# Packing the high neighbour slots of a quantile graph layer: 36 gather columns in seven groups instead of 43 in eight

## The chip, the cores and the metric

One Trainium2 chip, eight cores. Each core computes one graph of a batch of eight, on its own and without talking to the others. The time is the device time of the slowest core, in microseconds; the kernel before was timed in three runs.

## The reference

Per graph: 1024 nodes, 64 channels, a symmetric 0/1 adjacency with about four neighbours a node (at most 16 in these inputs), all nodes masked in.

```python
h = maximum(layernorm(x), 0)
# dilate: a node with m > 10 neighbours has every ceil(m/2)-th of them removed, both ways
valid = adj_d > 0                       # with the node itself
# per node and channel, over its valid neighbours' h, sorted:
agg = 0.25*quantile(0.25) + 0.5*quantile(0.5) + 0.25*quantile(0.75)   # linear interpolation
y = relu((h + agg) @ W1 + b1) @ W2 + b2
out = x + y
```

## The kernel before

**Order.** The 1024 nodes are sorted by degree and cut into eight tiles of 128. The tiles form six classes with as many neighbour slots as their largest degree needs: `CLASSES = (first tile, tiles, slots)`: class 0 is tile 0 with 14 slots, class 1 tile 1 with 7, class 2 tiles 2 and 3 with 5, class 3 tile 4 with 4, class 4 tiles 5 and 6 with 3, class 5 tile 7 with 2.

**Stages.** ScalarE turns adjacency rows into signs, TensorE folds them, VectorE reads up to eight neighbours of each node out of the folded words. Degrees are counted into places; one-hot matrices (`next_onehot` on VectorE, the last tile's on ScalarE) and TensorE move the records into the sorted order. The neighbours of tile 0 are listed separately and fully (`list_top`), with the removals of the dilation; `list_sorted` applies the removals to all tiles and writes `kept` (a mask) and `lists`.

**Gather.** For each tile and slot, one column: 128 nodes whose rows of h are to be fetched. TensorE first broadcasts a column's keys to all partitions (`broadcast_row`, four columns to a bank; ScalarE copies it to `key_row`), or the keys go through DRAM: SP writes `turned`, and reads it back as `class_rows`, and so also `place_row`. Then an engine compares them with each partition's eight node keys into one-hots (`next_gather_hot`, VectorE; five of eight tiles of group 1 on ScalarE), and TensorE multiplies: 8 tiles x 3 bf16 parts = 24 matmuls of 128x64 a column (`gather`, line 1562). There are four one-hot buffers. ScalarE copies the result into the sort's wires (`take_gathered`), one column at a time with the mask as its scale for groups 0 to 5, the two groups of class 0 whole. `GROUPS` names (class, first slot, last slot) of eight groups: 4, 6, 6, 4, 7, 2, 7 and 7 columns.

**Sort, sums, layers.** VectorE sorts the wires of each class by a network of max and min (`sort_layer`, lines 1018 and 1026), in the order 3, 4, 2, 1, 5, 0; a class's first layer waits until all its groups are evacuated. Weighted sums: classes 3 and 4 on POOL (`weighed`), the others on TensorE against scaled diagonals that ScalarE writes (`weight_matrices`), with three ranks of class 0 on VectorE. Then the two layers on batches [3, 4], [1, 2], [5], [0] (`hidden_layer`, `last_layer`, `take_part`, `subtract_part`), and a matmul against `unplace` one-hots that puts the nodes back into their order; six of these eight tiles are made by ScalarE in two passes of 1024 columns (`unplace_tiles`, lines 1387 and 1391), two by VectorE. `keep_busy` issues matmuls without use.

**What sets the order.** Every engine's program is written out by hand in a fixed order, and each runs it in that order; semaphores alone hold them together. SP's queue does all transfers: turned rows, `class_rows` of classes 2, 1 (this after gather 1) and 5, then `place_row` after the first late bank of rows has been copied (`rows_out`), then the weights, last the output. A graph whose degrees don't fit raises a flag (`read_flags`, `decide`), and then a slow general path runs instead.

## Time and profile before

| what | value |
|---|---|
| runs, median (lowest to highest) | 104.5 us (103.78 to 105.7) |
| profiled execution | 102.72 us |
| its span on core 2, the slowest | 101.0 us |
| spans of all cores | 98.1 to 101.0 us |
| TensorE matmuls busy, weight loads busy | 84.2 us (83%), 70.3 us (70%) |
| VectorE busy | 77.3 us (77%), 296 instructions |
| ScalarE busy | 64.0 us (63%), 150 instructions |
| POOL busy | 21.4 us (21%) |
| chain that ended last | TensorE 43%, ScalarE 19%, DMA 18%, VectorE 10% |

How to read it: busy time is the union of an engine's instructions, averaged over stages with different limits. The first 18 us are the adjacency's load. A matmul's duration includes its run through the array, so neighbouring ones overlap; start to start is what one costs. All times of the timelines are from the start of the span of core 2 unless another core is named.

### The profile page before, as it was taken

The page shows a single profiled execution, that of the slowest core. Times are in us where ns is not written, and L with a number is a line of the kernel's source. Part 1 is how long each engine was busy: PE and PEld are TensorE (multiplying, and loading weights), DVE is VectorE, ACT ScalarE, POOL GpSimd, SP SyncE. Part 2 cuts the span into 40 slices and gives each one's busy share as a digit, 9 for nine tenths or more (in the row PEclk, how much of TensorE's full clock was granted, in tenths as well). Part 3 has the DMA queues.
Part 4 walks back from the last instruction along what each step waited for, and adds up shares of the span by engine and source line. Part 5 has one row for each costly group of instructions (what it writes and reads, how often), then busy time and mean ns, then how long its engine had stood idle before and what let it go on. Part 6 is the DMA issues. An engine that isn't in the chain of part 4 may idle for free.

```text
span 101.0 us, 4153 instructions; the slowest of 8 cores (98.1 to 101.0 us)
## 1 busy us (share of the span) xinstructions
PE 84.2 (83%) x1740; PEld 70.3 (70%) x1740; DVE 77.3 (77%) x296; ACT 64.0 (63%) x150; POOL 21.4 (21%) x76
## 2 busy tenths in 40 slices
PE   0191897588999999999999999929999999999900
PEld 0170354254568999999999988728999987788900
DVE  1594089899989989999599999999955999930320
ACT  5026788609448999829739999983818693684000
POOL 7995694530000000000631920000000000000000
PEclk9999679999999999999999999996799999999996
DMA  2999999200000520006450000000000000000030
GB/s 41 219 248 292 318 315 361 79 0 3 6 0 14 109 69 6 0 6 71 95 97 0 6 0 6 6 0 0 0 6 0 6 0 0 0 10 0 6 106 17
DMA packets 2931, 6.37 MB, mean 63 GB/s; under 512 B 796, under 2 KB 1372, under 8 KB 2908
## 3 DMA queue, kind: packets, MB, share of 16 engines
q1 hardware_dynamic: 2908, 6.05, 23.0%
q8 instruction: 16, 0.26, 1.0%
q14 instruction: 7, 0.06, 0.2%
HBM read 5.51 MB, written 0.54 MB: 60 GB/s over the span
## 4 chain that ended last, share of the span: by engine, by line
PE 43%; ACT 19%; DMA 18%; DVE 10%; SPq 4%; issue 1%; DVEq 0%; ACTq 0%
DMA adj_in_sb<-in_adj 13%; PE ps L1562 9%; PE ps L1673 5%; DMA place_row<-turned_rows 5%; PE ps L1593 4%; ACT signs L1391 4%; SPq L555 4%; ACT arena L1349 4%; PE ps L1487 4%; PE ps L1641 3%; PE ps L1522 3%; ACT diag L1361 3%; DVE adj_in_sb L862 2%; PE ps L1501 2%; ACT off_place L1387 2%; ACT off_row L1387 2%
## 5 line engine op out<-in xcount | busy, mean ns | idle before, releaser
L1562 PE MATMUL ps<-h_parts,adj_in_sb 128*128 128x64 bf16 x576 | 19.4, 197 | 0.0
L1562 PEld LDWEIGHTS ps<-h_parts,adj_in_sb 128*128 128x128 f16 x576 | 18.8, 101 | 0.6 <-DVE adj_in_sb L862 0.5
L1018 DVE TENSOR_TENSOR arena<-arena 128x256 f32<-128x256 f32 (+5 forms) x45 | 14.2, 337 | 3.0 <-ACT arena L1353 2.2
L1562 PE MATMUL ps<-h_parts,gather_hot 128*128 128x64 bf16 x456 | 14.0, 193 | 0.0
L1562 PEld LDWEIGHTS ps<-h_parts,gather_hot 128*128 128x128 f16 x456 | 13.6, 98 | 0.2 <-issue 0.2
L1256 ACT ACTIVATE signs<-adj_in_sb,below 128x1024 f16<-128x1024 f32 x8 | 9.2, 1148 | 7.1 <-DMA adj_in_sb<-in_adj 7.0
L1026 DVE TENSOR_TENSOR arena<-arena 128x256 f32<-128x256 f32 (+5 forms) x42 | 13.6, 340 | 0.0
L1472 PE MATMUL ps<-eyes,ones_h 128*128 128x256 f16 x53 | 9.2, 328 | 4.6 <-POOL key_rows L621 4.6
L1472 PEld LDWEIGHTS ps<-eyes,ones_h 128*128 128x128 f16 x53 | 5.9, 120 | 7.1 <-POOL key_rows L621 4.6
L709 POOL TENSOR_TENSOR weighed<-arena,wgt 128x64 f32<-128x64 f32 (+1 forms) x8 | 2.6, 361 | 31.3 <-DVE wgt L996 27.5
L1361 ACT ACTIVATE diag<-ident,wgt 128x128 f32<-128x128 f32 x27 | 8.3, 395 | 0.0
L862 DVE TENSOR_SCALAR gather_hot<-class_rows,node_key 128x896 f16<-128x896 f16 (+1 forms) x16 | 6.1, 450 | 1.2 <-DMA class_rows<-turned_rows 1.2
L1375 ACT ACTIVATE y_parts<-ps 128x192 bf16<-128x192 f32 (+1 forms) x9 | 2.6, 294 | 6.1 <-PE ps L1641 3.7
L1349 ACT ACTIVATE arena<-ps,kept 128x64 f32<-128x64 f32 x29 | 6.4, 318 | 0.0
L862 DVE TENSOR_SCALAR adj_in_sb<-key_row,node_key 128x896 f16<-128x896 f16 x16 | 6.1, 456 | 0.0
L1522 PE MATMUL ps<-h_parts,onehot 128*128 128x64 bf16 x192 | 5.9, 193 | 0.0
L1522 PEld LDWEIGHTS ps<-h_parts,onehot 128*128 128x128 f16 x192 | 5.7, 98 | 0.1
L1673 PE MATMUL ps<-y_parts,signs 128*128 128x64 bf16 x168 | 5.7, 193 | 0.0
L1387 ACT ACTIVATE off_place<-place_row,place_key 128x1024 f16<-128x1024 f16 x4 | 4.6, 1150 | 1.8 <-DMA place_row<-turned_rows 1.8
L1673 PEld LDWEIGHTS ps<-y_parts,signs 128*128 128x128 f16 x168 | 5.3, 98 | 0.5 <-issue 0.3
L1462 PE MATMUL ps<-key_rows,ones_h 2*128 2x512 f16 x4 | 1.5, 384 | 4.2 <-ACT signs L1256 4.2
L1593 PE MATMUL ps<-diag,arena 128*64 128x128 f32 x40 | 5.0, 273 | 0.0
(214 smaller groups left out, 161.8 us busy)
## 6 DMA issues: line engine op xcount, KB each, us to landing
adj_in_sb<-in_adj SPq DMA_DIRECT2D x8, 512.0 KB, 10.1
class_rows<-turned_rows SPq DMA_DIRECT2D x1, 416.0 KB, 5.2
x_sb<-in_x SPq DMA_DIRECT2D x1, 256.0 KB, 2.9
table<-h_sb SPq DMA_DIRECT2D x1, 256.0 KB, 7.0
place_row<-turned_rows SPq DMA_DIRECT2D x1, 256.0 KB, 5.1
out<-yb SPq DMA_DIRECT2D x2, 128.0 KB, 2.8
class_rows<-turned_rows SPq DMA_DIRECT2D x1, 224.0 KB, 5.5
class_rows<-turned_rows SPq DMA_DIRECT2D x1, 64.0 KB, 5.3
```

What stands on the lines that cost most here:

```text
L862: note(nc.vector.tensor_scalar(like_keys(g, hot_buffers[g % HOT_BUFFERS][:, t, 0:n * P]), keys_of(g), node_key[:, t:t + 1], None, ALU.is_e ...
L1018: firsts.append(larger and note(nc.vector.tensor_tensor(exchange_at(k, m, c, larger), exchange_at(k, m, c, first), exchange_at(k, m, c, se ...
L1026: last = note(nc.vector.tensor_tensor(exchange_at(k, m, c, smaller), exchange_at(k, m, c, first), exchange_at(k, m, c, second), ALU.min), ...
L1256: act.activation(signs[:, t, :], adj_in_sb[:, t, :], ACT.Sign, bias=below[:, 0:1], accum_out=acc[:, t:t + 1]).then_inc(signed, 1)
L1349: last = act.activation(wires(k)[:, s, t, :], gathered_ps[bank_of[g]][:, j, :], ACT.Copy, scale=kept[:, r0 + t, s:s + 1])
L1361: last = act.activation(diag[:, diag_no(k, t, r), :], ident[:, :], ACT.Copy, scale=wgt[:, r0 + t, r:r + 1])
L1387: act.activation(off_row[i][:, :], place_row[:, :], ACT.Abs, bias=place_key[:, r:r + 1], scale=-1.0).then_inc(off_row_ready, 1)
L1472: nc.tensor.matmul(busy_ps[bank], ones_h[:, :], eyes[:, 0:2, :], start=True, stop=True)
L1522: last = nc.tensor.matmul(own_ps[stage][:, r, :], onehot[:, t, r * P:(r + 1) * P], h_parts[:, t, part, :], start=(t, part) == (0, 0), stop ...
L1562: last = nc.tensor.matmul(gathered_ps[bank_of[g]][:, j, :], hot[:, t, j * P:(j + 1) * P], h_parts[:, t, part, :], start=(t, j, part) == (0 ...
L1593: last = nc.tensor.matmul(into, G[:, where[i], t, :], diag[:, diag_no(k, t, i), :], start=False, stop=i == ranks - 1, skip_group_check=True)
L1673: last = nc.tensor.matmul(out_ps[half][:, t, :], unplace[:, r, node * P:(node + 1) * P], y_parts[:, r, part, :], start=(n, t, r, part) == ...
```

## The change

The high slots of a tile are needed by few of its nodes: as nodes are sorted by degree, by the first ones. Now a column need not be one slot of 128 nodes. Group 3 (`PACKED`) has four columns put together from pieces: slot 7 of the first 96 nodes of tile 0 beside slot 9 of its first 32; slot 8 of 64 nodes beside slot 4 of 64 nodes of tile 3; slot 2 of tile 6 beside slot 1 of tile 7; slot 6 of tile 1, and beside it slots 10 to 13 of the first 8 nodes of tile 0. The groups have 4, 5, 5, 4, 5, 6 and 7 columns. Limits of the flag follow: `caps` per piece, and for tile 0 a mask `over_slots` over its list.

ScalarE copies the packed group piece by piece to partition 0 on, without a mask (the keys are broadcast from `kept_keys`, masked already); the four small pieces go to `small` and from there by four transfers into the wires, and the sort of class 0 waits for them. POOL clears the wires that pieces fill in part. Class 4's sort now waits for group 3 too, as do those of classes 1, 2, 5 and 0.

`placed_rows` of groups 2, 4 and 5 replace `class_rows`; group 4's are two transfers and wait for the first own rows moved, not for gather 1. ScalarE makes a 384-column piece of the one-hot of tile 6. VectorE makes half of group 0's one-hots ahead of the top list, the other half and group 1's within its steps; the list's second eight maxima are written as integers. The sort of class 3 comes after group 3's one-hots. ScalarE's order changes: the first late row bank before the own rows, one unplace tile before and one after the packed group.

```diff
@@ -105,8 +105,30 @@
     NK = len(CLASSES)
     TOP = 0
-    GROUPS = [(3, 0, 4), (4, 0, 3), (2, 0, 3), (2, 3, 5), (1, 0, 7), (5, 0, 2), (0, 0, 7), (0, 7, 14)]
-    EARLY = 6
+    PACKED = 3
+    GROUPS = [[(3, 0, s) for s in range(4)],
+              [(4, 0, s) for s in range(3)] + [(4, 1, s) for s in range(2)],
+              [(2, 0, s) for s in range(5)],
+              [None] * 4,
+              [(2, 1, s) for s in range(4)] + [(5, 0, 0)],
+              [(1, 0, s) for s in range(6)],
+              [(0, 0, s) for s in range(7)]]
+    BLOCKS = [(0, 0, 96, 0, 0, 7), (0, 96, 32, 0, 0, 9), (1, 0, 64, 0, 0, 8), (1, 64, 64, 2, 1, 4),
+              (2, 0, 64, 4, 1, 2), (2, 64, 64, 5, 0, 1), (3, 0, 64, 1, 0, 6)]
+    SMALL_COLUMN, SMALL_AT, SMALL_ROWS, SMALL_SLOTS = 3, 64, 8, [10, 11, 12, 13]
+    UNUSED = (3, 96, 32)
+    def slots_at(k, t):
+        whole = {s for group in GROUPS for c in group if c and c[:2] == (k, t) for s in [c[2]]}
+        steps = [(rows, s + 1) for _, _, rows, k2, t2, s in BLOCKS if (k2, t2) == (k, t)]
+        if k == TOP:
+            steps.append((SMALL_ROWS, SMALL_SLOTS[-1] + 1))
+        return [(P, len(whole))] + sorted(steps, key=lambda step: -step[0])
...
@@ -560,13 +572,15 @@
             sp.wait_ge(rows_out, 2)
             sp.dma_start(turned_rows, turned[:, :]).then_inc(turned_stored, 16)
             sp.wait_ge(turned_stored, 16)
-            for k, r in ROW_TILES.items():
-                if k == 1:
-                    sp.wait_ge(gathered_sum, 2)
-                n = (CLASSES[k][1] - 1) * SHORT + CLASSES[k][2]
-                sp.dma_start(class_rows[k][:, 0:n, :].rearrange("p r m -> p (r m)"),
-                             turned_rows[r * SHORT:r * SHORT + n, :].rearrange("r m -> (r m)").partition_broadcast(P)
-                             ).then_inc(rows_in[k], 16)
+            for g, pieces in PLACED_ROWS.items():
+                if g == 4:
+                    sp.wait_ge(own_moved, 1)
+                at = 0
+                for r, n in pieces:
+                    sp.dma_start(placed_rows[g][:, at:at + n, :].rearrange("p r m -> p (r m)"),
+                                 turned_rows[r:r + n, :].rearrange("r m -> (r m)").partition_broadcast(P)
+                                 ).then_inc(rows_in[g], 16)
+                    at += n
             sp.wait_ge(rows_out, LATE + 1)
             sp.dma_start(place_row[:, :],
                          turned_rows[T * SHORT:T * SHORT + T, :].rearrange("r m -> (r m)").partition_broadcast(P)
@@ -575,6 +589,10 @@
             sp.dma_start(b1s[:, :], b1.rearrange("(h a) -> h a", a=1)).then_inc(weights_in, 16)
             sp.dma_start(w2s[:, :], W2).then_inc(weights_in, 16)
             sp.dma_start(b2s[:, :], b2.rearrange("(a c) -> a c", a=1)).then_inc(weights_in, 16)
+            sp.wait_ge(small_out, 1)
+            for i, slot in enumerate(SMALL_SLOTS):
+                sp.dma_start(wires(TOP)[0:SMALL_ROWS, slot, 0, :],
+                             small[i * SMALL_ROWS:(i + 1) * SMALL_ROWS, :]).then_inc(small_in, 16)
             general = general_taken(sp)
             for half in range(2):
...
@@ -877,23 +901,24 @@
                 dve.wait_ge(top_folded, 1)
                 step(nc.vector.max(top_words[:, 0:8], top_fold_ps))
-                step(nc.vector.match_replace(fold_rest[:, :], top_words[:, 0:8], top_fold_ps, 0.0))
-                step(nc.vector.max(top_words[:, 8:16], fold_rest[:, :]))
+                rest_made = note(nc.vector.match_replace(fold_rest[:, :], top_words[:, 0:8], top_fold_ps, 0.0))
+                note(nc.vector.tensor_copy(top_int[:, 0:8], top_words[:, 0:8]))
+                dve.wait_ge(*rest_made)
                 shape = [P, FOLD, LIST]
-                note(nc.vector.tensor_scalar(mask_steps[:, :], skip_step[:, :], srec[:, 0, R_MASK:R_MASK + 1], None,
-                                             ALU.mult))
-                step(nc.vector.tensor_copy(top_int[:, :], top_words[:, :]))
+                fill = next_gather_hot
+                step(nc.vector.max(top_int[:, 8:16], fold_rest[:, :]), lambda: note(nc.vector.tensor_scalar(
+                    mask_steps[:, :], skip_step[:, :], srec[:, 0, R_MASK:R_MASK + 1], None, ALU.mult)))
                 note(nc.vector.tensor_scalar(top_key[:, :], top_int[:, :], N - 1, None, ALU.bitwise_and))
                 step(nc.vector.tensor_tensor(top_bits[:, :, :], top_int[:, :].unsqueeze(1).to_broadcast(shape),
-                                             bit_masks[:, :].unsqueeze(2).to_broadcast(shape), ALU.bitwise_and))
+                                             bit_masks[:, :].unsqueeze(2).to_broadcast(shape), ALU.bitwise_and), fill)
                 step(nc.vector.tensor_tensor(top_nodes[:, :, :], top_key[:, :].unsqueeze(1).to_broadcast(shape),
-                                             fold_at[:, :].unsqueeze(2).to_broadcast(shape), ALU.add))
+                                             fold_at[:, :].unsqueeze(2).to_broadcast(shape), ALU.add), fill)
                 cand0 = top_cand[:, 0, :].rearrange("p (q e) -> p q e", q=FOLD)
                 step(nc.vector.scalar_tensor_tensor(cand0, top_bits[:, :, :], 0.0, top_nodes[:, :, :],
-                                                    ALU.is_gt, ALU.mult))
+                                                    ALU.is_gt, ALU.mult), fill)
                 own = srec[:, 0, R_OWN:R_OWN + 1]
                 step(nc.vector.scalar_tensor_tensor(top_cand[:, 1, :], top_cand[:, 0, :], own, top_cand[:, 0, :],
-                                                    ALU.not_equal, ALU.mult))
+                                                    ALU.not_equal, ALU.mult), fill)
                 L0, L1, L2, L3, L4, L5 = [top_list[:, i, :] for i in range(6)]
                 fill = early_gather_hot
                 step(nc.vector.max(L0[:, 0:8], top_cand[:, 1, :]), fill)
...
@@ -1221,7 +1255,8 @@
             cast_places()
             while made["onehot"] < len(VECTOR_ONEHOTS):
                 next_onehot()
-            gather_hot_through(0)
+            while made["gather_hot"] < T // 2:
+                next_gather_hot()
             dve.wait_ge(srec_in, 2)
             list_top()
             list_sorted()
@@ -1229,14 +1264,16 @@
             mark_present()
             count_present()
             gather_hot_through(2)
-            sort_together([(3, 0)], {0: [quantile_places], 1: [rank_distances]})
+            quantile_places()
+            rank_distances()
             gather_hot_through(3)
+            sort_together([(3, 0)])
             rank_weights()
             gather_hot_through(4)
             sort_together([(4, 0)])
             gather_hot_through(5)
             read_flags()
-            gather_hot_through(7)
+            gather_hot_through(6)
             sort_together([(2, 0)])
             sort_together([(1, 0)], {2: [decide]})
             for r in UNPLACE_BY_VECTOR:
...
                 act.wait_ge(gathered_sum, g + 1)
-                if g < EARLY:
-                    for j in range(n):
-                        _, t, s = pe_cols[a + j]
-                        last = act.activation(wires(k)[:, s, t, :], gathered_ps[bank_of[g]][:, j, :], ACT.Copy,
-                                              scale=kept[:, r0 + t, s:s + 1])
+                gathered = gathered_ps[bank_of[g]]
+                if g == PACKED:
+                    act.wait_ge(arena_clear, 1 + len([b for b in BLOCKS if b[3] != TOP]))
+                    a = SMALL_AT
+                    act.activation(small[:, :], gathered[a:a + 32, SMALL_COLUMN, :], ACT.Copy).then_inc(small_out, 1)
+                    for j, a, rows_, k, t, slot in sorted(BLOCKS, key=lambda b: b[3] == TOP):
+                        last = act.activation(wires(k)[0:rows_, slot, t, :], gathered[a:a + rows_, j, :], ACT.Copy)
+                elif g in MASKED:
+                    for j, (k, t, slot) in enumerate(GROUPS[g]):
+                        r = CLASSES[k][0] + t
+                        last = act.activation(wires(k)[:, slot, t, :], gathered[:, j, :], ACT.Copy,
+                                              scale=kept[:, r, slot:slot + 1])
                 else:
-                    flat = wires(k).rearrange("p s t c -> p (s t) c")
-                    last = act.activation(flat[:, s0 * nt:s0 * nt + n, :], gathered_ps[bank_of[g]][:, 0:n, :], ACT.Copy)
+                    k = GROUPS[g][0][0]
+                    n = columns[g]
+                    last = act.activation(wires(k)[:, 0:n, 0, :], gathered[:, 0:n, :], ACT.Copy)
                 last.then_inc(evacuated[g], 1)
             def weight_matrices(k):
...
@@ -1399,33 +1447,33 @@
             act.wait_ge(kept_ready, 1)
             take_gathered(0)
+            rows(LATE, LATE + 1)
             take_own(1)
+            take_gathered(1)
             act.wait_ge(dist_ready, 1)
             act.activation(dist[:, :, :, :], dist[:, :, :, :], ACT.Abs).then_inc(tent_step, 1)
             act.wait_ge(tent_step, 1)
             for q in range(3):
                 last = act.activation(tent[:, :, q, :], dist[:, :, q, :], ACT.Relu, bias=share3[:, q:q + 1], scale=-1.0)
             last.then_inc(tents_ready, 1)
-            take_gathered(1)
-            rows(LATE, LATE + 2)
-            rows(LATE + 2, len(ROW_BANKS))
             take_gathered(2)
-            unplace_tiles(0)
+            rows(LATE + 1, len(ROW_BANKS))
+            unplace_tiles(0, 1)
             take_gathered(3)
+            unplace_tiles(1, 1)
+            take_gathered(4)
             act.wait_ge(weights_ready, 1)
             weight_matrices(2)
-            take_gathered(4)
             take_gathered(5)
             act.wait_ge(weights_in, 64)
             sums_of(0)
             unplace_tiles(2)
             hidden_of(0)
             take_part(0, 0)
-            take_gathered(6)
             weight_matrices(1)
             take_part(0, 1)
             take_part(0, 2)
-            take_gathered(7)
+            take_gathered(6)
             weight_matrices(5)
             unplace_tiles(4, 1)
             sums_of(1)
...
@@ -1537,23 +1587,33 @@
                     nc.tensor.matmul(turned_ps[i % 2][SHORT * T:(SHORT + 1) * T, :], place_h[:, :], ident_h[:, :],
                                      start=True, stop=True, skip_group_check=True).then_inc(rows_ready, 1)
                     return
+                def broadcast(keys, r, slot, column, first, places):
+                    return nc.tensor.matmul(row_ps[i % 2][:, column, first:first + places],
+                                            keys[:, r, slot:slot + 1].to_broadcast([P, P]), ident_h[:, 0:places],
+                                            start=True, stop=True, skip_group_check=True)
+                if what == PACKED:
+                    for column, first, places, k, t, slot in BLOCKS:
+                        broadcast(kept_keys, CLASSES[k][0] + t, slot, column, first, places)
+                    for j, slot in enumerate(SMALL_SLOTS):
+                        broadcast(kept_keys, 0, slot, SMALL_COLUMN, SMALL_AT + j * SMALL_ROWS, SMALL_ROWS)
+                    broadcast(kept_keys, 0, SMALL_SLOTS[-1], *UNUSED).then_inc(rows_ready, 1)
+                    return
                 for j in range(n):
-                    k, t, s = pe_cols[a + j]
-                    keys = keys_h if k in EARLY_CLASSES else kept_keys
-                    column = keys[:, CLASSES[k][0] + t, s:s + 1]
-                    last = nc.tensor.matmul(row_ps[i % 2][:, j, :], column.to_broadcast([P, P]),
-                                            ident_h[:, :], start=True, stop=True)
+                    k, t, slot = GROUPS[what][a + j]
+                    last = broadcast(keys_h if what in EARLY_KEYS else kept_keys, CLASSES[k][0] + t, slot, j, 0, P)
                 last.then_inc(rows_ready, 1)
             def gather(g, meanwhile=None):
-                a, n = group_cols[g]
+                n = columns[g]
                 hot = hot_buffers[g % HOT_BUFFERS]
                 if g >= len(GATHER_BANKS):
                     pe.wait_ge(evacuated[g - len(GATHER_BANKS)], 1)
                 for t in range(T):
                     if t >= T - SCALAR_HOTS.get(g, 0):
-                        pe.wait_ge(scalar_hot_ready, 2 + scalar_hots_before[g] + t - (T - SCALAR_HOTS[g]) + 1)
+                        pe.wait_ge(scalar_hot_ready, 3 + scalar_hots_before[g] + t - (T - SCALAR_HOTS[g]) + 1)
                     else:
                         before = max([0] + [hots_through[h] for h in VECTOR_HOT_GROUPS if h < g])
...
@@ -1728,15 +1788,15 @@
                 nc.tensor.matmul(all_ps, ones_f[0:TOPS, :], spread[0:TOPS, :, :], start=True, stop=True).then_inc(told, 1)
             move_own(1, [tell] + [lambda: None] * 4)
-            gather(1)
             def late_row(i):
                 if i == 0:
                     pe.wait_ge(late_keys_ready, 1)
                 broadcast_row(LATE + i)
-            gather(2, {1 + 2 * i: lambda i=i: late_row(i) for i in range(len(ROW_BANKS) - LATE)})
-            gather(3)
+            gather(1, {5: lambda: late_row(0)})
+            gather(2)
+            gather(3, {1: lambda: late_row(1), 4: lambda: late_row(2)})
             gather(4)
             sum_class(3)
```

## Rows read from the trace of the kernel before

**Rows 1.** Spans and mean granted TensorE clock of the cores

```profile
core 1: 98.8 us, clock 0.995
core 2: 101.0 us, clock 0.958
core 3: 100.9 us, clock 0.959
...
core 6: 99.8 us, clock 0.997
```

**Rows 2.** Timeline of TensorE, core 2: start, us, instruction, count, [idle before]

```profile
31.08 2.96 PE L1562 MATMUL ps<-h_parts,gather_hot 128*128 128x64 bf16 x96
...
39.93 4.36 PE L1562 MATMUL ps<-h_parts,gather_hot 128*128 128x64 bf16 x144
...
67.93 0.20 PE L1639 MATMUL ps<-b_parts,ones_h 3*128 3x64 bf16 x1 [1.77 <-ACT layers_sb L1397]
...
69.69 2.45 PE L1562 MATMUL ps<-h_parts,adj_in_sb 128*128 128x64 bf16 x42
...
75.98 0.43 PE L1588 MATMUL ps<-ident,h_own 128*64 128x128 f32 x2
...
89.63 0.43 PE L1603 MATMUL ps<-ident,h_own 128*64 128x128 f32 x2
```

**Rows 3.** Windows of core 2, TensorE: stretch, length, busy (count), granted clock, DMA

```profile
70.00:72.00 2.00, 2.00 (x42) 0.50 0.00 0
```

**Rows 4.** Timeline of TensorE, core 6, ahead of the last layer

```profile
68.12 0.20 PE L1639 MATMUL ps<-b_parts,ones_h 3*128 3x64 bf16 x1 [1.25 <-ACT layers_sb L1397]
```

**Rows 5.** Timeline of VectorE, core 2

```profile
40.73 2.72 DVE L862 TENSOR_SCALAR adj_in_sb<-class_rows,node_key 128x768 f16<-128x768 f16 x8
...
53.04 0.41 DVE L1018 TENSOR_TENSOR arena<-arena 128x256 f32<-128x256 f32 x1
...
55.03 2.76 DVE L862 TENSOR_SCALAR gather_hot<-class_rows,node_key 128x256 f16<-128x256 f16 x8
...
58.41 5.72 DVE L862 TENSOR_SCALAR adj_in_sb<-key_row,node_key 128x896 f16<-128x896 f16 x15
64.06 0.41 DVE L1018 TENSOR_TENSOR arena<-arena 128x256 f32<-128x256 f32 x1
...
76.76 0.62 DVE L1018 TENSOR_TENSOR arena<-arena 128x448 f32<-128x448 f32 x1 [2.16 <-ACT arena L1353]
...
87.75 0.55 DVE L1026 TENSOR_TENSOR arena<-arena 128x192 f32<-128x192 f32 x2
```

**Rows 6.** Timeline of ScalarE, core 2

```profile
24.68 0.61 ACT L1292 ACTIVATE onehot<-off_place,ones_f 128x384 f16<-128x384 f16 x1
...
42.12 0.30 ACT L1315 ACTIVATE h_own<-ps 128x64 f32<-128x64 f32 x1
42.22 0.31 ACT L1316 ACTIVATE arena<-ps 128x64 f32<-128x64 f32 x1
...
53.09 1.15 ACT L1387 ACTIVATE off_place<-place_row,place_key 128x1024 f16<-128x1024 f16 x1 [1.79 <-DMA place_row<-turned_rows]
...
58.05 3.03 ACT L1361 ACTIVATE diag<-ident,wgt 128x128 f32<-128x128 f32 x10
60.97 1.93 ACT L1349 ACTIVATE arena<-ps,kept 128x64 f32<-128x64 f32 x9
...
63.11 1.18 ACT L1387 ACTIVATE off_place<-place_row,place_key 128x1024 f16<-128x1024 f16 x1
...
67.27 0.60 ACT L1397 ACTIVATE layers_sb<-ps,b1s 128x384 f32<-128x384 f32 x1
```

**Rows 7.** The chain that ended last, core 2: start, us, what

```profile
47.89 5.11 DMA place_row<-turned_rows
```

**Rows 8.** Timeline of POOL, core 2, weighing class 4

```profile
55.24 1.60 POOL L709 TENSOR_TENSOR weighed<-arena,wgt 128x128 f32<-128x128 f32 x4 [3.82 <-DVE arena L1026]
```

**Rows 9.** Timeline of TensorE, core 1, before the first fold

```profile
10.76 0.60 PE L1462 MATMUL ps<-key_rows,ones_h 2*128 2x512 f16 x1 [2.52 <-ACT signs L1256]
```

123 lines of the change are left out of this document (67 added, 56 removed).

## The prediction, made before the changed kernel was run

> **What bounds the kernel now.** I began with the cores. Cores 2 and 3 ended last, with the lowest granted clock; core 6 kept its clock and still ended 1.2 us before core 2 [rows 1]. So the end hangs on work and, to a smaller part, on the clock. The timeline of TensorE on core 2 then shows dense work from 31.08 to 95 us with one hole worth naming: 1.77 us ahead of the last layer of batch 0, where it waits for the hidden layer from ScalarE [rows 2]. After it 42 gather matmuls took 2.45 us; by the step from 96 matmuls in 2.96 us to 144 in 4.36 us one costs 29.2 ns, so 42 should take 1.2. The granted clock was 0.50 just then, the 1.2 GHz level [rows 3]. Core 6 idled 1.25 us at that place and kept its clock, 0.997 over the whole span [rows 1, 4]. Behind the last gather TensorE runs 13.65 us (75.98 to 89.63) to the sum of class 0, and from there 11.37 us to the end of the span (101.0) [rows 1, 2].
>
> VectorE's timeline shows the second limit. The sort of class 0 starts at 76.76 after a wait of 2.16 for ScalarE's copy, and its last smaller halves start at 87.75, just ahead of 89.63 [rows 5]. So both engines arrive there together, with TensorE later by about 1 us. The number that decides is the end of the last gather; VectorE may gain at most what it has waited.
>
> **The sum**, in the clock of core 2; each step starts where its last wait ends.
>
> Columns: 43 become 36, so 7 x 24 = 168 matmuls go, at 29.2 ns 4.9 us of TensorE [rows 2]. Eight VectorE one-hots go and most others become narrower. A 768-wide one costs (2.72 - 0.42)/7 = 0.33 us, an 896-wide one 5.72/15 = 0.38 [rows 5]; I take 0.30 for 640.
>
> Front: ScalarE makes one 384-wide one-hot more, two passes of 0.61 [rows 6], before it takes the records. Between nothing (VectorE is spared one) and 1.2 us, I take 0.1 at the first gather, since a pass of the kind starts about 0.5 behind the last and fills a wait of ScalarE for TensorE. The list steps lose a cast and gain four 512-wide one-hots that fill the gaps between dependent steps; I take 0.1 more, bound 0 to 4 x 0.4. Gather 1 then starts at 40.1 instead of 39.93. The fuller copy of kept keys and the mask over the slots replace instructions of the same kind: nothing. The memsets added on VectorE and POOL stand in the load phase, where both wait for input; nothing, and at most 1 us on POOL, whose products TensorE needs only at 31.
>
> Gathers: 1 has 120 matmuls (3.5) and one bank of rows (0.4, twelve narrow broadcasts): 44.0. Gather 2: 47.5. Gather 3, the packed one, 2.8 plus two banks: 50.7. Gather 4: 54.2; sum of class 3: 54.6.
>
> ScalarE, meanwhile: the last row bank at 50.0, then one unplace tile, two passes of 1.04 (four took 63.11 to 67.27) [rows 6], to 52.2. Its transfer of place_row is now released at 43.7 by the first late bank, not at 47.89, and with 5.11 us [rows 7] lands at 48.9; the wait of 1.79 that ScalarE had goes. Only then does it copy the packed group, eight unmasked copies. Neighbouring unmasked 64-wide copies start 0.10 apart (42.12, 42.22), masked ones 9 in 1.93, 0.21 apart, and one alone takes 0.3 [rows 6]. I take 0.11, as these have no mask either: group 3 is evacuated at 53.15.
>
> A new wait hangs on that. Class 4 now has a slot in the packed group, so its sort waits for this copy, and the one-hots of group 5 stand behind that sort on VectorE. The sort takes 1.99 (53.04 to 55.03) [rows 5]: 55.15, first one-hot ready at 55.6. TensorE was free at 54.6: **a new hole of about 1.0 us**. Gather 5 (144): 59.8, sum of class 4 60.4, gather 6 from 60.5.
>
> ScalarE takes gather 5 (six masked, 1.3) by 61.1 and the sums by 61.5, then two unplace tiles (4.16) and the hidden layer (0.5) [rows 6]: 66.2. TensorE has done hidden layer 0 and five tiles of gather 6 at 64.5: **the second hole is 1.7 us**, as now. Last layer 1.4, three tiles 1.8: 69.5. The second subtraction, now behind the gather, waits for seven weight matrices on ScalarE (2.1, as ten take 3.03 [rows 6]): 70.35. With 13.65 the sum of class 0 starts at 84.0 instead of 89.63.
>
> VectorE: group 5's 768-wide one-hots run beside POOL's weighing; there eight 256-wide ones took 2.76 us, more than two thirds of what eight 768-wide ones needed without [rows 5, 8], so I add 1.1: 58.9. Group 6 to 62.3, sorts of classes 2, 1, 5 with the two unplace tiles 10.5 (64.06 to 74.6): 72.8. Class 0 takes 11.1 to its larger halves: 83.9 [rows 5]. So it meets TensorE to 0.1 us, and no more is to be had from gathers alone. The four small transfers of the high slots are issued near 52 and have 20 us.
>
> End without a fall of the clock: 101.0 - 5.65 = 95.35. A fall after the second hole costs what it cost now: last gather matmuls and last layer, about 1.65 us (1.25 for the 42 alone, 2.45 less 1.2, and a third of that around them) [rows 2, 3]: 97.0. Cores whose first steps come later, like core 6, stand 0.9 behind: 96.3 and 97.9. The slowest of eight cores I put at 97.4, against 101.0. The profiled execution took 102.72 for its 101.0; so it becomes 99.1, 3.5% less. The three timed runs had a median of 104.5, 1.8 above that execution; by the same ratio **100.8 us**.
>
> Why a fall stands in the forecast: the two cores whose mean clock is near 0.958, 2 and 3, both lost it at this hole of 1.77, core 6 with 1.25 did not, and the new hole is as long as the longer one on every core, so that the slowest of eight will hardly be spared [rows 1, 2, 4]. Length alone does not decide: an idle of 2.52 us near 10.8 left core 1 at a mean of 0.995 [rows 1, 9]. The Trainium skill's page "TensorE: Matmul & The Clock Gate" (What's actually happening) says the gate samples activity freely, without regard to when a kernel starts, so the same hole may or may not cost. By that, some cores would fall and others not; the trace agrees, core 2 falling after 1.77 us and core 1 not after 2.52.
>
> **Rivals.**
> - *Forecast*, 0.54; own range 99.5 to 102.4.
> - *No fall on the slowest core*, 0.12. For: core 1 kept the clock over a longer idle early on. Against: cores 2 and 3 at this very place. 96.3, so 104.5 x 98.0/102.7 = 99.7.
> - *The packed copies are slow*, 0.16: narrow pieces that cross partitions cost as masked ones, 0.21, or do not overlap, 0.3 each. Then the first hole is 1.8 to 2.5 us, and a second fall of 1.65 joins it: 97.4 + 0.8 + 1.65 = 99.9, 103.4; with 0.3 each, 104.1. The Trainium skill's page "ScalarE: Activation LUTs" (Rules for kernel authors) budgets some 0.3 us for each activation beside its elements, which speaks for this side; rows 6 show 0.10 between starts.
> - *The front is longer*, 0.10: the four one-hots and the two passes all lie on the list's chain, up to 2.6 us. 97.4 + 1.4 = 98.8 in the middle, 102.2; at worst 103.5.
> - *Slower*, 0.07: place_row is late. Its transfer now follows three others of turned rows on SP's queue (group 4 in two pieces, group 5) released near 36. If transfers run one after another at 5.2 us, it lands at 56.7; the unplace tile and the packed copies behind it end at 59.8, and from there VectorE's serial work needs 42.2 us to the end: 102.0, with the late cores 102.9, 106.4 us. It decides from a landing at 55.7 (evacuation 58.8, span 101.0). For: a queue is shared, and ScalarE did wait for this transfer. Against: 5.11 us came with weight loads behind it [rows 7].
> - *It does not do what it says*, 0.01: a graph overflows the smaller slots and the general path runs, far over 1 ms (64 rounds of 128 matmuls of 512 columns). The degrees of the eight graphs, sorted and held against the new limits, overflow nowhere.
>
> **The range**: 98.9 (no fall, and the hidden layer's hole half gone) to 103.4 (slow copies), which leaves out the slower case and the tails. Faster by over 2% (below 102.4) 0.72: nearly all of the first two and a third of copies and front. Within 2%: 0.21. Slower: 0.07. Two per cent is about what this kernel's runs, 103.78 to 105.7, can tell from no change.
>
> **What would show it.** Right: gather matmuls 864 instead of 1032; a hole ahead of gather 5 of about 1 us whose releaser is VectorE's one-hot; a hole of 1.7 ahead of the last layer; no wait of ScalarE for place_row; class 0's sort starting near 72.8 with no wait before it. Wrong: packed copies starting over 0.2 apart; ScalarE idle at an unplace tile; TensorE waiting ahead of the sum of class 0, which would say that VectorE is the bound; or the clock at 0.50 twice on the slowest core.

## Result and the profile after

The changed kernel takes **105.62 us** (median of 6 runs, 104.64 to 107.22) against 104.44 us for the kernel before (6 runs, 103.27 to 105.7): ratio 1.031, 95% interval 1.017 to 1.045. It is slower, by 1.7 to 4.5%, where 3.5% faster was forecast (100.8 us); the range ended at 103.4. Ratios here and below leave out executions in which one die (four of the eight cores) ran slower as a whole, medians and ranges hold them too, so a ratio is not the quotient of two medians. The profiled execution took 106.19 us; its cores, and beside them [rows 1]:

```profile
core: us from the first to the last instruction, mean granted TensorE clock
core 2: 104.5 us, clock 0.941
core 4: 99.9 us, clock 0.970
core 6: 102.2 us, clock 0.961
core 7: 101.8 us, clock 0.955
```

TensorE does issue fewer gather matmuls, 864 (480 + 384) and not 1,032. The time went into where it stands still. TensorE's timeline of core 2 (start, duration, line, operation, tiles, count, idle time before it and what ended it), to be read beside [rows 2]:

```profile
40.46 2.79 PE L1622 MATMUL ps<-h_parts,gather_hot 128*128 128x64 bf16 x90
43.43 1.00 PE L1622 MATMUL ps<-h_parts,gather_hot 128*128 128x64 bf16 x29
46.91 0.20 PE L1622 MATMUL ps<-h_parts,gather_hot 128*128 128x64 bf16 x1 [2.47 <-issue]
46.95 5.91 PE L1622 MATMUL ps<-h_parts,adj_in_sb 128*128 128x64 bf16 x144
...
55.19 3.66 PE L1622 MATMUL ps<-h_parts,gather_hot 128*128 128x64 bf16 x120
...
61.34 5.91 PE L1622 MATMUL ps<-h_parts,gather_hot 128*128 128x64 bf16 x144 [2.13 <-DVE gather_hot L885]
...
73.65 0.20 PE L1699 MATMUL ps<-b_parts,ones_h 3*128 3x64 bf16 x1 [1.59 <-ACT layers_sb L1445]
...
75.04 3.46 PE L1622 MATMUL ps<-h_parts,adj_in_sb 128*128 128x64 bf16 x63
...
92.93 0.43 PE L1663 MATMUL ps<-ident,h_own 128*64 128x128 f32 x2
```

Three idle times, and behind each a stretch whose matmuls cost more than before: 144 in 5.91 us behind the first two, where [rows 2] have 4.36 for 144, and 63 in 3.46 us behind the third. The kernel before had the last of the three alone. The same stretches by window (busy time of each engine, then the granted clock under PEclk, and what the DMA engines moved):

```profile
core 2: us, PE busy (x) PEld busy (x) DVE busy (x) ACT busy (x) POOL busy (x), PEclk, DMA share, GB/s
44.50:46.50 2.00, 0.00 (x0) 0.00 (x0) 2.00 (x9) 0.76 (x6) 0.00 (x0) 1.00 0.17 52
47.00:52.50 5.50, 5.50 (x139) 5.50 (x140) 4.75 (x17) 2.68 (x11) 2.07 (x6) 0.69 0.19 49
61.40:67.00 5.60, 5.60 (x142) 5.60 (x142) 5.57 (x15) 3.39 (x13) 3.13 (x7) 0.70 0.01 3
75.10:78.30 3.20, 3.20 (x64) 3.20 (x63) 3.08 (x12) 2.37 (x8) 0.00 (x0) 0.51 0.02 5
```

Full speed is 2.4 GHz (1.00), the lower of the two levels 1.2 GHz (0.50). So the clock was at the lower level for a part of the second and third stretch and for nearly all of the last. The first hole is of another kind than the rest: "issue" means that no engine and no transfer that the kernel waits on released it. It stands ahead of the last matmul of gather 1, whose neighbours need the same one-hot. On the eight cores it is 0.43 to 2.47 us, and on cores 0, 4 and 7 another of 0.68 to 0.95 us follows in gather 2; the kernel before has none of 0.4 us or more in its gathers.

The second hole is the one that was forecast, longer. VectorE and then ScalarE on core 2:

```profile
49.99 3.07 DVE L885 TENSOR_SCALAR gather_hot<-placed_rows,node_key 128x640 f16<-128x640 f16 x8
58.78 0.42 DVE L1045 TENSOR_TENSOR arena<-arena 128x256 f32<-128x256 f32 x1 [5.73 <-ACT arena L1392]
...
60.78 4.20 DVE L885 TENSOR_SCALAR gather_hot<-placed_rows,node_key 128x768 f16<-128x768 f16 x8
...
80.35 0.62 DVE L1045 TENSOR_TENSOR arena<-arena 128x448 f32<-128x448 f32 x1 [1.67 <-ACT arena L1401]
```

```profile
54.73 1.14 ACT L1435 ACTIVATE off_place<-place_row,place_key 128x1024 f16<-128x1024 f16 x1
55.90 1.15 ACT L1439 ACTIVATE signs<-off_place,ones_f 128x1024 f16<-128x1024 f16 x1
57.07 0.22 ACT L1390 ACTIVATE small<-ps 32x64 f32<-32x64 f32 x1
57.20 1.46 ACT L1392 ACTIVATE arena<-ps 64x64 f32<-64x64 f32 x7
...
67.29 1.34 ACT L1396 ACTIVATE arena<-ps,kept 128x64 f32<-128x64 f32 x6 [2.50 <-PE ps L1622]
...
73.01 0.58 ACT L1445 ACTIVATE layers_sb<-ps,b1s 128x384 f32<-128x384 f32 x1
```

VectorE waits 5.73 us for the packed copy (L1392), sorts, and only then makes the one-hot that TensorE waits for at 61.34. ScalarE puts the packed copy behind an unplaced tile of two passes (54.73 to 57.05), and its seven copies take 1.46 us, 0.21 apart; they had been put at 0.11. ScalarE itself never waits for place_row, as forecast.

### The profile page after: what moved, and what is told of

It is laid out like the page before. It is cut to its first block, busy times and chain, and to the rows that moved or that the text cites. A ratio compares the mean times of both kernels' runs of the same rounds, so it can differ in the third digit from the quotient of the medians.

```text
span 104.5 us, 3842 instructions; the slowest of 8 cores (99.9 to 104.5 us)
## 1 busy us (share of the span) xinstructions
PE 83.3 (80%) x1576; PEld 68.7 (66%) x1576; DVE 75.6 (72%) x299; ACT 64.2 (61%) x154; POOL 22.2 (21%) x81
## 4 chain that ended last, share of the span: by engine, by line
PE 59%; DMA 12%; ACT 10%; issue 5%; SPq 4%; DVE 4%; DVEq 0%; ACTq 0%
PE ps L1622 22%; DMA adj_in_sb<-in_adj 12%; PE ps L1572 5%; PE ps L1733 5%; PE ps L1653 4%; SPq L567 4%; PE ps L1535 4%; PE ps L1701 3%; PE ps L1551 2%; ACT off_place L1435 2%; ACT signs L1439 2%; PE ps L1682 2%; PE ps L1667 1%; PE ps L1520 1%; PE ps L1592 1%
## 5 line engine op out<-in xcount | busy, mean ns | idle before, releaser
L1622 PE MATMUL ps<-h_parts,gather_hot 128*128 128x64 bf16 x480 | 16.7, 199 | 4.6 <-issue 2.5
L1622 PEld LDWEIGHTS ps<-h_parts,gather_hot 128*128 128x128 f16 x480 | 16.1, 102 | 5.0 <-issue 4.9
L1622 PE MATMUL ps<-h_parts,adj_in_sb 128*128 128x64 bf16 x384 | 15.2, 209 | 0.0
L1622 PEld LDWEIGHTS ps<-h_parts,adj_in_sb 128*128 128x128 f16 x384 | 14.7, 109 | 0.6 <-issue 0.5
L1396 ACT ACTIVATE arena<-ps,kept 128x64 f32<-128x64 f32 x25 | 5.7, 318 | 7.6 <-PE ps L1622 7.0
L885 DVE TENSOR_SCALAR gather_hot<-placed_rows,node_key 128x640 f16<-128x640 f16 (+1 forms) x16 | 7.3, 524 | 0.0
L1439 ACT ACTIVATE signs<-off_place,ones_f 128x1024 f16<-128x1024 f16 x5 | 5.8, 1150 | 0.1
L1435 ACT ACTIVATE off_place<-place_row,place_key 128x1024 f16<-128x1024 f16 x5 | 5.7, 1142 | 0.0
L885 DVE TENSOR_SCALAR adj_in_sb<-key_row,node_key 128x512 f16<-128x512 f16 (+1 forms) x16 | 5.2, 398 | 0.0
L790 DVE MAX8 word_int<-ps 128x8 int32<-128x256 f32 x8 | 3.0, 418 | 2.9 <-PE ps L1512 2.9
```

Source lines behind the costliest of these rows:

```text
L885: note(nc.vector.tensor_scalar(hot_buffers[g % HOT_BUFFERS][:, t, 0:n * P], keys_of(g), node_key[:, t:t + 1], None, ALU.is_equal), gather_ ...
L1396: last = act.activation(wires(k)[:, slot, t, :], gathered[:, j, :], ACT.Copy, scale=kept[:, r, slot:slot + 1])
L1435: act.activation(off_row[i][:, :], place_row[:, :], ACT.Abs, bias=place_key[:, r:r + 1], scale=-1.0).then_inc(off_row_ready, 1)
L1439: act.activation(unplace[:, UNPLACE_BY_SCALAR[first + i], :], off_row[i][:, :], ACT.Relu, bias=ones_f[:, 0:1], scale=-1.0).then_inc(scalar ...
L1622: last = nc.tensor.matmul(gathered_ps[bank_of[g]][:, j, :], hot[:, t, j * P:(j + 1) * P], h_parts[:, t, part, :], start=(t, j, part) == (0 ...
```

## What TensorE waited for in gather 1

A candidate for "issue" is the engine's own program. The trace records, on a DMA queue of kind "instruction" that the kernel does not use, blocks of 16,384 bytes which in the kernel before start 3.3 to 4.5 us apart in the gathers, and up to 5.5 us apart where a transfer of rows or of place_row runs. The Trainium skill's page "Runtime: NRT & Kernel Launch" (Instruction fetch mechanics) says that each engine's instruction memory is refilled in 16 KiB blocks of 256 instructions over a DMA queue of its own, while the current ones run, and that the cost of a crossing is "mostly hidden". The trace agrees on the size: a gather matmul and its weight load are two instructions in 29.2 ns [rows 2], so 256 last 3.7 us. It agrees on the 256 more closely still. Count TensorE's matmuls and weight loads in the trace in order of time: in the gathers of all fourteen kernels of this document there are 70 idle times of kind "issue" of 0.2 us or more, and every one stands at one of three places of the program, behind 1,212, 1,467 or 1,724 instructions in the packed kernels (1,211 or 1,723 in the others), which is 255 and 257 apart. They stand where one block ends, whatever is computed there. On the cost the trace does not agree here, as follows. The starts of the blocks around gather 1, core 2, and what the DMA queue of SP's transfers moved meanwhile in the changed kernel (counted from the trace's packet records):

```
block starts, us   before:  32.35  37.01  40.38  44.03  49.01
                   after:   32.98  36.73  44.62  48.50  52.60
queue of SP, after, core 2:
38.4 to 42.0 us   packets of 1,024 bytes (group 4's rows, first piece, 4 rows a packet)
41.7 to 44.2 us   packets of   256 bytes (group 4's rows, second piece, 1 row a packet)
43.9 to 44.7 us   packets of 1,536 bytes (group 5's rows, 6 rows a packet)
44.62 us          the instruction block starts
```

The block due near 40.4 starts when the run of row packets is at its end. On the other cores it starts up to 0.9 us before the last packet of group 5's rows, and within 0.5 us of the last one of 256 bytes. And the start of the late block fixes the end of TensorE's idle time on every core:

```
after, core               0      1      2      3      4      5      6      7
late block starts     44.01  45.19  44.62  42.97  42.21  43.72  44.49  44.19
TensorE goes on       46.34  47.52  46.91  45.24  44.43  45.98  46.72  46.63
difference             2.33   2.33   2.29   2.27   2.22   2.26   2.23   2.44
idle time before it    0.99   1.78   2.47   0.89   0.43   0.86   2.37   1.92
```

The idle time varies by a factor of six, the difference by 0.22 us. SP issues the three pieces where the change put them, in one run from own_moved 1 on (the four transfers of this line are group 2's rows and then these three):

```profile
32.70 5.88 SPq L580 DMA_DIRECT2D placed_rows<-turned_rows  x4
44.24 0.32 SPq L585 DMA_DIRECT2D place_row<-turned_rows  x1
```

In the kernel before one of three row transfers, class 1's, waited for the end of gather 1 (`gathered_sum` 2, as groups count from 0; the expectations below call it the sum of gather group 2), so that a block fell into the gap. That this order is the cause is what the experiments test, with twelve more kernels. Runs of the kernel before on the chips used had medians of 103.2 to 104.4 us, so ratios are the safer number.

## Experiments

**1. Group 4's and 5's rows later.**

```
             for g, pieces in PLACED_ROWS.items():
                 if g == 4:
-                    sp.wait_ge(own_moved, 1)
+                    sp.wait_ge(gathered_sum, 2)
```

> The changed kernel, but SP releases the row transfers of group 4 (and with them those of group 5 behind it) only after gather 1, as the kernel before did, not after the first own rows. Theory: TensorE ran out of instructions. The block of instructions that it loads while it works (queue q8) started at 44.62 us on core 2, behind the packets of group 4 and 5 rows that ran from 38 to 44.6, where the kernel before had loaded one at 40.38; TensorE then stood from 44.44 to 46.91 with no wait in sight. So here the hole at the end of gather 1 is gone on every core (under 0.3 us, now 0.43 to 2.47), with it the half clock over gather 2 on core 2, and the time falls by 2 to 4 us against the changed kernel, to 101.5 to 103.5. Rival: the hole comes from the twelve narrow broadcasts that now stand inside gather 1; then it stays at 0.4 to 2.5 us and the time stays near 105.6.

Measured: 105.34 us, ratio 1.014 (0.998 to 1.030). Core 2:

```profile
52.60 1.06 PE L1622 MATMUL ps<-h_parts,gather_hot 128*128 128x64 bf16 x31 [1.49 <-DVE gather_hot L885]
55.19 4.28 PE L1622 MATMUL ps<-h_parts,gather_hot 128*128 128x64 bf16 x89 [1.52 <-issue]
...
70.90 0.20 PE L1699 MATMUL ps<-b_parts,ones_h 3*128 3x64 bf16 x1 [1.58 <-ACT layers_sb L1445]
```

The idle time in gather 1 is gone on all cores (none of 0.2 us is left). But another of kind issue, 0.84 to 1.55 us, stands in gather 4, since all transfers, the weights' too, now run there without a gap: on core 2 the blocks start at 41.34, 45.37 and then 52.92, and TensorE goes on 2.27 us after the last of these. And the rows come too late for their one-hots (TensorE waits up to 1.54 us), and place_row behind them too late for ScalarE (1.05 to 2.90 us). The time expected, 101.5 to 103.5, was missed; the stall moved with the transfers.

**2. The early rows in the kernel before.** The opposite edit there:

```
                 if k == 1:
-                    sp.wait_ge(gathered_sum, 2)
+                    sp.wait_ge(own_moved, 1)
```

> The kernel before, with one wait changed: the row transfer of class 1, 224 KB, is released after the first own rows are moved (near 36 us) and not after gather 1. Nothing else of the change is in it. Theory: the transfer runs from 38 on, the block of instructions that was loaded at 40.4 waits for it, and a hole without a releaser shows in gather 1 or 2; as this is one transfer with 1792 bytes a row and not three with 256 to 1536, the hole may be shorter than in the changed kernel: 0.5 to 2.5 us on most cores, time 1 to 4 us over the kernel before. Rival (narrow broadcasts inside gather 1, or something in the new order of TensorE): no hole, same time as before or up to 1 us less, since VectorE's wait of 1.24 for these rows goes.

Measured: 102.8 us, ratio 0.988 (0.968 to 1.009), and no idle time of kind issue. A miss: the block is hardly late, it starts 4.0 to 4.9 us after the one before it (at 40.1 to 41.9 us), where the kernel before has 3.4 to 4.5. Class 1's rows and class 5's behind them are a run of 2.7 to 3.5 us here, not of 5.1 to 6.7 as on the cores of the changed kernel. So it isn't enough that one transfer is early; it looks as if the run has to be long. Experiment 7 takes that up.

**3 and 4. ScalarE's order, on top of experiment 1.** The packed copy ahead of the first two unplaced tiles; then also the first hidden layer ahead of the next two.

```
+            take_gathered(3)
             unplace_tiles(0, 1)
-            take_gathered(3)
+            take_gathered(4)
+            unplace_tiles(1, 1)
```

> As the one with the later rows, and ScalarE copies the packed group ahead of the first unplace tile, and the second unplace tile after group 4. Theory on the second loss: the hole of 2.13 us ahead of gather 5 is the packed copy standing behind an unplace tile of 2.3 us; VectorE's sort of class 4 and group 5's one-hots wait for it. The copy then ends 1.7 us after gather 3, sort and first one-hot take 2.4 more, TensorE is free 4.0 after gather 3: hole 0 to 0.4 us, no fall of the clock there. The time falls by another 1.5 to 3 us, to 99 to 101. Rival: TensorE is not what sets the end, VectorE's chain from the evacuation on is; then the gain comes all the same as the evacuation is 2.3 earlier. Rival: the copies are not the bound but the one-hots beside POOL's weighing; then the hole stays over 1.5 us.

> As the one before, and ScalarE makes the hidden layer of batch 0 ahead of the two unplace tiles instead of behind them. Theory: the hole of 1.6 us ahead of the last layer is these 4.16 us on ScalarE, in the changed kernel as in the one before (1.77). It goes; the first split of the parts comes later on ScalarE, by less than TensorE's three tiles take. Another 1 to 2.5 us less where TensorE sets the end, time 97.5 to 100. Rival: VectorE sets the end by then, with 12.5 us from the start of class 0's sort to the output: under 0.5 us less, and TensorE waits ahead of the sum of class 0.

Measured: 106.53 us (4 runs, 106.09 to 106.81) and 105.1 us (6 runs, 103.64 to 105.89), neither with a ratio, so these two times say little; both lie far over the 99 to 101 and 97.5 to 100 expected. In the first the idle time ahead of group 5 is gone and 1.24 us stand ahead of hidden layer 0 instead; in the second these 1.24 us are still there, the 1.77 ahead of the last layer are gone, and 1.95 us stand ahead of the second subtraction. TensorE still idles 0.5 to 1.7 us for instructions in group 4 (on one core of the second not at all), and waits there up to 1.8 us for late rows, as in experiment 1. These two orders only move ScalarE's lateness along: it has more passes of unplaced tiles than fit before the layers.

**5. The transfers spread.** Group 4's first piece stays early; the second piece and group 5's rows wait for the end of gather 1 (`gathered_sum` 2), the weights for that of gather 3 (`gathered_sum` 4).

```
                 for r, n in pieces:
+                    if g == 4 and at:
+                        sp.wait_ge(gathered_sum, 2)
                     sp.dma_start(placed_rows[g][:, at:at + n, :] ...
...
+            sp.wait_ge(gathered_sum, 4)
             sp.dma_start(w1s[:, :], W1).then_inc(weights_in, 16)
```

> The changed kernel with SP's row transfers spread: the first piece of gather group 4's rows (4 of its 5 rows) goes where it goes now, behind own_moved 1 near 36 us; its second piece and the rows of group 5 wait for the sum of gather group 2, as class 1's rows did in the kernel before; the weights wait for the sum of gather group 4. Theory (TensorE's instruction blocks stand behind SP's row transfers): a block then finds a free stretch before and after the early piece, the idle time of kind issue in the first gather goes from 0.4-2.5 us on the eight cores to under 0.3 us, none over 0.3 us appears later, and the idle times of 2.1 us ahead of group 5 and 1.6 us ahead of the last layer stay, so 101 to 103 us. Rival (the length of the queue's work, and not its place, decides, so the stall only moves as it did with all transfers late): a stall of 0.8 to 1.5 us again in group 4, 105 to 106 us.

Measured: **103.02 us** (10 runs), ratio 0.999 (0.994 to 1.003). Core 2:

```profile
45.22 4.36 PE L1625 MATMUL ps<-h_parts,adj_in_sb 128*128 128x64 bf16 x144
...
53.15 2.77 PE L1625 MATMUL ps<-h_parts,gather_hot 128*128 128x64 bf16 x89 [0.17 <-issue]
...
58.07 4.40 PE L1625 MATMUL ps<-h_parts,gather_hot 128*128 128x64 bf16 x144 [1.79 <-DVE gather_hot L888]
...
68.87 0.20 PE L1702 MATMUL ps<-b_parts,ones_h 3*128 3x64 bf16 x1 [1.59 <-ACT layers_sb L1448]
```

The blocks start at 37.94, 41.92, 45.43 and 50.84; gather 1 has no hole on any core, and group 4 shows 0.73 us on core 4, 0.46 on core 5 and under 0.2 elsewhere (at most 0.3 was expected). Three lines in SP's queue turn 3.1% slower into no change: ratio 1.031 to 0.999. The two later holes stay, as expected.

**6. ScalarE relieved too.** Experiment 5, with the packed copy first, one tile between the class sums and the hidden layer, and two tiles given to VectorE behind its weighing of the top class.

```
-    UNPLACE_BY_SCALAR = [4, 5, 1, 2, 7, 0]
-    UNPLACE_BY_VECTOR = [6, 3]
+    UNPLACE_BY_SCALAR = [4, 5, 7, 0]
+    UNPLACE_BY_VECTOR = [6, 1, 2, 3]
...
+            for r in UNPLACE_BY_VECTOR[2:]:
+                unplace_tile(r)
```

> The kernel of e5_spread, with ScalarE's work around the packed group in another order: the packed copy of group 3 comes ahead of the first two unplaced tiles, one tile comes between the class sums and the first hidden layer, and tiles 1 and 2 go from ScalarE to VectorE, behind its weighing of the top class. Theory (the 2.1 us ahead of group 5 and the 1.6 us ahead of the last layer are ScalarE's, which copies the packed rows 0.20 us apart behind two unplaced tiles of about 1.2 us): both idle times fall below 0.5 us, TensorE's last gather ends 2 us sooner, and 97.5 to 100 us. Rival (rows of group 4 and VectorE's one-hots are as late as ScalarE, so the idle time goes to them): the holes come back ahead of group 4 or the sums, 101 to 104 us.

Measured: **98.0 us** (97.43 to 98.77), ratio 0.949 (0.939 to 0.959): faster than both kernels. TensorE, then VectorE, on core 2:

```profile
56.36 4.39 PE L1626 MATMUL ps<-h_parts,gather_hot 128*128 128x64 bf16 x144 [0.26 <-DVE gather_hot L888]
...
65.50 0.20 PE L1703 MATMUL ps<-b_parts,ones_h 3*128 3x64 bf16 x1
...
69.72 0.26 PE L1714 MATMUL ps<-y_parts,minus_ident 128*128 128x64 bf16 x3 [0.75 <-ACT y_parts L1428]
...
84.50 1.71 PE L1671 MATMUL ps<-diag,arena 128*64 128x128 f32 x14 [0.51 <-DVE arena L1048]
```

```profile
53.80 0.43 DVE L1048 TENSOR_TENSOR arena<-arena 128x256 f32<-128x256 f32 x1 [0.56 <-ACT arena L1397]
...
73.61 0.62 DVE L1048 TENSOR_TENSOR arena<-arena 128x448 f32<-128x448 f32 x1
...
86.03 0.88 DVE L859 TENSOR_SCALAR signs<-place_row,place_key 128x1024 f16<-128x1024 f16 x2
```

The last layer waits for nothing, and VectorE comes to the sort of class 0 at 73.61 with no wait before it, where the changed kernel had 80.35 and a wait of 1.67. From 53.80 to the two tiles at 86.03 VectorE is not stopped again, and at 84.50 TensorE waits for it ahead of the sum of class 0: VectorE is now the bound. Seven cores end within 0.4 us of one another (95.3 to 95.7). The block boundary still costs 0.46 and 0.60 us in gather 4, on cores 6 and 4.

**7. The kernel before, starved.** Class 1's rows early, and place_row without its wait for ScalarE's row copies, so that all transfers go in one run.

```
                 if k == 1:
-                    sp.wait_ge(gathered_sum, 2)
+                    sp.wait_ge(own_moved, 1)
...
-            sp.wait_ge(rows_out, LATE + 1)
             sp.dma_start(place_row[:, :], ...
```

> The kernel before with all of SP's transfers sent back to back from own_moved 1 near 36 us: class 1's rows no longer wait for the sum of group 2, and place_row no longer for ScalarE's row copies; nothing else is changed. Theory (instruction blocks stand behind a long run of row transfers, whatever the kernel): TensorE shows an idle time of kind issue of 0.4 to 2.5 us in gather group 1 or 2 of this kernel too, which it does not have as it stands, and the next stretch runs at a granted clock near 0.5 on those cores, so 105 to 108 us. Rival (the stall belongs to the new code of the changed kernel, its packed columns or its longer program): no such idle time, 103 to 105 us.

Measured: 101.22 us, ratio 0.978 (0.966 to 0.989). Core 4, TensorE and then SP's queue:

```profile
40.77 3.96 PE L1561 MATMUL ps<-h_parts,gather_hot 128*128 128x64 bf16 x130
45.83 0.57 PE L1561 MATMUL ps<-h_parts,gather_hot 128*128 128x64 bf16 x14 [1.10 <-issue]
46.24 1.21 PE L1561 MATMUL ps<-h_parts,adj_in_sb 128*128 128x64 bf16 x36
```

```profile
33.14 5.75 SPq L567 DMA_DIRECT2D class_rows<-turned_rows  x3
38.93 0.43 SPq L570 DMA_DIRECT2D place_row<-turned_rows  x1
```

The stall appears in the kernel before too, 0.49 to 1.10 us on five cores and 0.20 to 0.24 us on the other three, and again TensorE goes on 2.2 to 2.6 us after the late block starts (43.47 and 45.83 here). So it belongs to no code of the change. From the first packet of class 1's rows to the last of place_row the run lasts 3.6 to 5.4 us on the eight cores, between experiment 2 and the changed kernel, and so do the stalls lie between theirs. The time was expected the other way, and that half of the expectation fell: the granted clock stayed at 1.00 after the stall (46 to 50 us) on every core, and place_row, which comes sooner, takes away ScalarE's wait of 1.79 [rows 6] and with it the hole ahead of the last layer, which is on no core any more. That was worth more than the stall cost.

**8 and 9. The two cures in the kernel before.** The tile shift of experiment 6 alone; then with place_row sent without its wait for ScalarE, class 1's rows staying where they are.

> The kernel before with the same shift of unplaced tiles as in e6_unplace, and nothing packed: tiles 1 and 2 go from ScalarE to VectorE behind its weighing of the top class, so that ScalarE comes to the first hidden layer two tiles sooner. Theory (the 1.8 us ahead of the last layer are ScalarE's): that idle time falls below 0.5 us, and 101 to 103 us. Rival (VectorE's top sort sets the end on its own, 2.16 us of it waiting only for TensorE): 103.5 to 105 us.

> The kernel before with the tile shift of e8_before_unplace, and place_row sent as soon as the rows ahead of it, without its wait for ScalarE's row copies: the same two helps that e6_unplace has, with nothing packed. Theory (the packing saves TensorE 2 to 3 us once ScalarE and the queues are in order): 100 to 101 us, so e6_unplace stays 2 to 3 us below it. Rival (the gain of e6_unplace is the shift and the earlier transfer, and the packing gives nothing): 98 to 99 us.

Measured: 101.29 us, ratio 0.975 (0.964 to 0.986), and 101.03 us, ratio 0.977 (0.968 to 0.985), both about as expected. In either kernel no idle time of 0.4 us or more is left ahead of a layer on any core; in the second one stands in a gather, 0.98 us of kind issue on core 7. So the two helps do the same thing, they make ScalarE early enough, and don't add up: TensorE is then at work without a gap and sets the end. Against experiment 6 this prices the packing with all that the change reorders for it: 0.949 / 0.977 = 0.971, 2.9% or 3 us, at the upper end of the 2 to 3 expected. The two intervals leave some 1.5 to 4.3%.

**10. One transfer of three moved.**

```
+                if g == 5:
+                    sp.wait_ge(gathered_sum, 2)
```

> The changed kernel with one transfer of three moved: both pieces of group 4's rows go behind own_moved 1 as they do now, group 5's rows (6 of 1,536 bytes a partition) wait for the sum of gather group 2. Theory (TensorE's instruction block starts where the run of row packets ends): the block behind the one near 37 us starts at the end of the second piece, some 0.7 us sooner than in the changed kernel (which has 44.6 us on core 2, 42.2 on core 4), and the idle time of kind issue in gather group 1 is 0.5 to 1 us shorter on every core, not gone; 103.5 to 105 us. Rival (any row transfer in flight holds it for the same time, or it is one transfer that decides): the idle time is as long as in the changed kernel, or gone altogether.

Measured: 104.22 us, ratio 1.010 (0.999 to 1.022). The idle times in gather 1 are 1.75, 0, 1.86, 0.85, 1.19, 1.15, 1.48 and 1.17 us on cores 0 to 7, 1.18 in the mean against 1.46 in the changed kernel, and the second ones, 0.68 to 0.95 us on three cores there, are gone. The mean shrank by 0.3, less than the 0.5 to 1 expected, and on cores 0, 4 and 5 the idle time is longer than in the changed kernel; with one trace of each, 0.3 us may be chance. On core 2 the 256-byte packets took until 45.4 us in this run. So this experiment does not single out the transfer that decides. What held is the distance: TensorE goes on 2.31 us after the block's start there (45.37), and 2.3 to 3.0 us on the others. Core 1, whose block starts at 42.35, has no idle time.

**11 and 12. The two cures apart.** The spread transfers with the packed copy first and no tile given away; and the changed kernel with ScalarE's cure alone.

> The kernel of e5_spread with the packed copy of group 3 ahead of the first two unplaced tiles, and no tile given to VectorE: it parts what e6_unplace did in two. Theory (the packed copy behind two tiles is what group 5 waits for, and two tiles too many on ScalarE are what the layers wait for): the 1.8 to 2.1 us ahead of group 5 fall to 0.5 us, 1.2 to 1.6 us stay ahead of a hidden or a last layer, 101 to 102.5 us. Rival (the order alone does it): 98 to 99.5 us; or it gives nothing, as in e3_copy_first: 103 us.

> The changed kernel with the order of the packed copy and the tile shift of e6_unplace, and SP's transfers where the change has them. With the changed kernel (105.6 us), e5_spread (103.0) and e6_unplace (98.0) it fills the table of the two cures. Theory (the cures act on different idle times of TensorE, the instruction block's in gather group 1 and ScalarE's from group 5 on, so that they add up): the idle time of kind issue of 0.4 to 2.5 us is back in group 1, the one ahead of group 5 is below 0.5 us, and 100 to 101.5 us, 2 to 3 us over e6_unplace. Rival (once ScalarE is sooner VectorE sets the end, and hides TensorE's stall): 98 to 99 us.

Measured: 101.62 us, ratio 0.981 (0.970 to 0.993), and 101.56 us, ratio 0.985 (0.980 to 0.990). Core 2 of the first, core 5 of the second:

```profile
63.65 0.91 PE L1685 MATMUL ps<-layers_sb,w1s 64*128 64x384 f32 x2 [1.23 <-ACT layers_sb L1419]
...
68.28 0.20 PE L1702 MATMUL ps<-b_parts,ones_h 3*128 3x64 bf16 x1 [1.77 <-ACT layers_sb L1448]
```

```profile
46.81 0.20 PE L1623 MATMUL ps<-h_parts,gather_hot 128*128 128x64 bf16 x1 [2.01 <-issue]
46.85 5.91 PE L1623 MATMUL ps<-h_parts,adj_in_sb 128*128 128x64 bf16 x144
```

In the first the hole ahead of group 5 is down to 0.4 us and ScalarE's lateness stands at the layers, as expected; 0.43 to 0.77 us of kind issue are left in gather 4 on five cores. In the second the instruction stall is back, 0.49 to 2.41 us on seven cores, and behind it the slower matmuls (5.91 us for 144 on core 5). This trace also tells the price of the stall from that of the clock. On cores 0, 2, 4 and 5 (stalls of 1.79 to 2.41 us) the granted clock fell to 0.50 behind it, and they span 98.5 to 99.5 us. On cores 1, 3, 6 and 7 (stalls of 0.40 to 1.94 us) it stayed at 1.00, and they span 95.5 to 96.3 us, hardly more than in experiment 6. So most of what the stall costs here is the clock behind it. The time, 101.56 us, is just over the 100 to 101.5 expected, and 3.6 us over experiment 6 where 2 to 3 were. As a table of ratios to the kernel before:

```
                            transfers as changed   transfers spread
ScalarE as changed                 1.031                0.999
ScalarE's cure                     0.985                0.949
```

The spread takes off 0.032 and 0.036, ScalarE's cure 0.046 and 0.050: they act on different idle times and add up, as the theory had it, as far as intervals of 0.005 to 0.014 to either side of each ratio can tell.

## Why the prediction was wrong

**The failing step** is the one that moved the rows' transfers. The sum costed transfers by their landing alone (place_row at 48.9, four small ones with 20 us to spare), and as far as that goes it was right: nothing waited for data. What was put at nothing, because no one was named who might need the DMA engines near 40 us, is TensorE's own instruction block. It came 4 us late and stopped TensorE for 0.43 to 2.47 us on the eight cores, and on core 2 the lower clock behind it cost 1.5 us more. The block was in the trace of before, at 40.38 on core 2, between two groups of transfers. None of the rivals held this mechanism; the one on SP's queue ("slower", 0.07) looked at who waits for place_row, not at who else is served beside it. Its 106.4 us lies near the 105.62 measured by luck, as ScalarE never waited for place_row.

**The account for core 2**, in the prediction's own steps, as the measured lateness grows:

```
step                            predicted  measured  late by   its part
gather 1 starts                      40.1     40.46      0.4   front
gather 2 starts                      44.0     46.95      3.0   hole of 2.47 (not in the sum)
gather 4 starts                      50.7     55.19      4.5   half clock behind it, 5.91 for 4.36
gather 5 starts                      55.6     61.34      5.7   hole of 2.13, not 1.0
last layer starts                    66.2     73.65      7.5   half clock again, 5.91 for 4.40
end, one fall of clock               97.0     104.5      7.5
```

- **Columns**: right. 864 matmuls, and in place of 4.9 us the packing is worth 3 us once nothing else is in the way (experiments 6 and 9), since VectorE becomes the bound, as the prediction had warned. That VectorE needs 42.2 us from the packed copy to the end was right too: in experiment 6, 53.80 to 95.7, 41.9 with its two tiles more.
- **Front**: 0.2 late was expected, 0.53 measured (39.93 to 40.46). The list's steps are 0.5 later, in the "told" step near 37.7; a term that was too small, within its bounds.
- **Hole ahead of group 5**: the mechanism was right (packed copy, sort of class 4, one-hot, in this order), its size wrong: 2.13 on every core, not 1.0. The packed copies start 0.21 apart, not 0.11; they end 0.64 us later for it. Another 0.26 is the tile ahead of them: its two passes, each waiting for the other, start 1.17 apart and take 2.34 us together, not 2.08. The last 0.2 is spread over the steps from gather 4's start to the first one-hot. The rival "copies slow" named exactly this and gave 1.8 to 2.5 us for it; it had a chance of 0.16.
- **Hole ahead of the last layer**: 1.7 expected, 1.58 to 1.59 on all eight cores. Right.
- **Clock**: one fall was forecast for the slowest core; it had three stretches below full speed. One was taken because a hole as long as the longest of before stands on every core. The prediction named a second fall as a sign of being wrong, and it came.
- **What a hole does to the clock**: the prediction let a hole of one length cost on some cores and not on others. The changed kernel bears that out: the hole of 2.13 us ahead of group 5 is on all eight cores, and right behind it the granted clock fell on cores 2, 3 and 7 only; 1.92 us in gather 1 left core 7 at 1.00, 2.01 at the same place cost core 5 of experiment 12 its clock. But the case that the prediction gave for it, core 1 of the kernel before keeping its clock over 2.52 us near 10.8, was misread. The clock record of that core begins only near 15.9 us, its mean of 0.995 says nothing of the time before, and the matmuls behind the idle time went at half pace there:

```profile
11.30 1.89 PE L1464 MATMUL ps<-signs,eyes 128*128 128x512 f16 x4
...
17.89 1.04 PE L1464 MATMUL ps<-signs,eyes 128*128 128x512 f16 x4
```

What decides between the cores stays open.

- **VectorE's sort of class 0**: expected at 72.8 with a wait of next to nothing, came at 80.35 after 1.67.

What is shown: TensorE waits for its instruction block (the three places, and the fixed distance from the block's start), the order of the transfers makes that stall (experiments 1, 5, 7, 12), and the stall, the ScalarE holes and the clock behind them account for both the loss and what the cures give back. What is only argued: how the block is held. It starts about as the run of row packets ends, but whether it waits behind packets in the same DMA engines or for memory that all eight cores read then, no run told apart. The engines were not full: their mean busy share on core 2 was 0.22, 0.11 and 0.07 from 38 to 40, 40 to 42 and 42 to 44 us. How long a run must be is open too: 2.7 to 3.5 us made no stall (experiment 2), 3.6 to 5.4 us one of 0.20 to 1.10 us (experiment 7), 5.1 to 6.7 us one of 0.43 to 2.47 us (the changed kernel), with one trace of each kernel, and core 1 of experiment 10 had none beside a run of 5.7 us. Nor was a ScalarE with its one-hot given back tried by itself.

## What to carry to other kernels

A transfer that is moved has a second price beside its landing: the program itself comes over DMA. Before packing transfers of many small packets into a run of about 4 us or more next to dense matmuls, look in the trace where the engine's instruction blocks start, and leave them a gap; an idle time whose releaser is "issue" and that varies from core to core is the sign, above all where it stands 256 instructions, or a multiple, from the next of its kind. A saving on one engine is only worth what the next one allows, so ask first which engine's work stands in front of the new wait: two tiles moved off ScalarE gave the kernel before 2.5% (experiment 8), nearly what 168 matmuls fewer are worth (2.9%).

## What the runs showed of the hardware

- TensorE's instruction blocks, 16,384 bytes, started 3.3 to 4.5 us apart in the gathers of the kernel before, and 7.9 us apart (36.73 to 44.62 on core 2) beside a run of broadcast transfers from 38.4 to 44.7 us. TensorE went on 2.2 to 2.4 us after such a block started, on eight cores of eight, and 2.1 to 2.6 us in 68 of the 70 stalls of all kernels (2.9 and 3.0 in the other two). The stalls stand 255 to 257 instructions, or twice that, from one another.
- The transfer of one row to 128 partitions (32 KB in 128 packets of 256 bytes) takes the queue as long as that of four rows (128 packets of 1,024 bytes): 1.5 to 1.6 us against 1.5 to 1.9 from the first packet to the last on the eight cores of experiment 5, where the two run apart, and 1.6 to 4.3 us for either in the changed kernel, where they follow each other. Here the number of packets counts, not their bytes.
- Copies out of PSUM by ScalarE: 64-wide ones to all 128 partitions start 0.10 apart without a mask [rows 6], but unmasked copies of 32 to 96 partitions 0.21 apart. The Trainium skill's page "ScalarE: Activation LUTs" (Rules for kernel authors) budgets some 0.3 us for an activation (with a bias operand) beside its elements; between starts the trace shows less in both, while one copy alone takes 0.30 [rows 6].
- VectorE's eight 640-wide one-hots took 3.07 us beside POOL's work in the changed kernel (49.99 on) and 2.45 us without it (41.45 on), eight 768-wide ones 4.20 us beside it (60.78 on) against 2.72 without in the kernel before [rows 5].
